# Attention with bias: scores, bias and their maximum in one VectorE pass per head, and the gate's reciprocal on GpSimd

### Which function is being tuned?

```python
# x: (1, 256, 256, 128); 4 heads of 32 channels; gn is a group norm over 32 groups
def attention(x, Wq, Wk, Wv, Wb, Wo, Wg):          # layer 0, rows of x are independent
    q, k, v = (x @ W for W in (Wq, Wk, Wv))         # each (1, 256, 256, 4, 32)
    bias = x @ Wb                                   # (1, 256, 256, 4), shared by all rows
    scores = einsum("bnqhd,bnkhd->bnqkh", q, k) * 128 ** -0.5 + bias[:, None]
    weights = softmax(scores, axis=-2)              # over the keys k
    out = einsum("bnqkh,bnkhd->bnqhd", weights, v)
    return out @ Wo * sigmoid(x @ Wg)

x = x + attention(gn(x), ...)
x = x + selective_scan_block(gn(x), ...)            # layer 1: convolution, a scan in 4 directions, layer norm
```

### What does the change do?

Per block, the addition over all heads and the reduction over all heads become four fused instructions, one per head, each with its maximum as a second output; the score matmuls wait for the maximum instead of the sum. The four reciprocals per tile leave VectorE, and GpSimd computes the same as a power of -1 with a tensor of -1 as second operand. On VectorE the small reciprocal of the sums is placed ahead of the fused instructions, behind their waits.

```diff
@@ -302,6 +302,7 @@
     tiles, BLOCKS = L // T, 4
     KC = N // P
     SCALE = float(C) ** -0.5
+    LOWEST = -3.0e38
 
     sb = lambda name, shape: es.enter_context(nc.sbuf_tensor(f"at_{name}", shape, F32))
     ps = lambda name, shape: es.enter_context(nc.psum_tensor(f"at_{name}", shape, F32))
@@ -318,6 +319,7 @@
     top, low = sb("top", [P, 4, HEADS]), sb("low", [P, 4, HEADS])
     total, inverse = sb("total", [P, 4, HEADS]), sb("inverse", [P, 4, HEADS])
     ones, inverse_wide = sb("ones", [P, HEADS, HD]), sb("inverse_wide", [P, 2, C])
+    minus_ones = sb("minus_ones", [P, P])
     ET = sb("ET", [P, 2, HEADS, KC, P])
     OT, OT_inverse = sb("OT", [P, J, T]), sb("OT_inverse", [P, P])
     gated = sb("gated", [P, T])
@@ -335,8 +337,8 @@
     normed, q_made, k_made, g_made, v_made, out_made = map(
         sem, ("normed", "q_made", "k_made", "g_made", "v_made", "out_made"))
     q_copied, k_copied, g_exp, v_copied = map(sem, ("q_copied", "k_copied", "g_exp", "v_copied"))
-    gate_step, gated_made, x1_made, measured = map(sem, ("gate_step", "gated_made", "x1_made", "measured"))
-    scored, biased, topped, lowered, exped = map(sem, ("scored", "biased", "topped", "lowered", "exped"))
+    gate_summed, gate_inverted, gated_made, x1_made, measured = map(sem, ("gate_summed", "gate_inverted", "gated_made", "x1_made", "measured"))
+    scored, topped, lowered, exped = map(sem, ("scored", "topped", "lowered", "exped"))
     inverse_spread = sem("inverse_spread")
     turned, ET_copied, inverted, inverse_turned, inverse_copied, weighed, OT_made = map(
         sem, ("turned", "ET_copied", "inverted", "inverse_turned", "inverse_copied", "weighed", "OT_made"))
@@ -355,7 +357,7 @@
         for qc in range(KC):
             sp.dma_start(bias[:, qc, :, :],
                          bias_dram.rearrange("h (c q k) -> q c h k", c=KC, k=N)[:, qc, :, :]).then_inc(w_loaded, 16)
-        sp.wait_ge(zeroed, 4)
+        sp.wait_ge(zeroed, 5)
         for row in (0, PAD - 1):
             sp.dma_start(x1_dram[:, row, :], margin[:, :]).then_inc(margin_stored, 16)
 
@@ -392,6 +394,7 @@
         nc.gpsimd.memset(x1[:, :, :, :], 0.0).then_inc(zeroed, 1)
         nc.gpsimd.memset(q[:, :, :, :], 0.0).then_inc(zeroed, 1)
         nc.gpsimd.memset(ones[:, :, :], 1.0).then_inc(zeroed, 1)
+        nc.gpsimd.memset(minus_ones[:, :], -1.0).then_inc(zeroed, 1)
 
         def spread_inverse(t, b):
 
@@ -409,6 +412,12 @@
             wait(pool, measured, t.upto(1, 1 - J))
             nc.gpsimd.tensor_tensor(x1[:, t.j, :, 1:N + 1], gated[:, :].rearrange("c (r p) -> c r p", r=2),
                                     xres[:, t.j, :].rearrange("c (r p) -> c r p", r=2), ALU.add).then_inc(x1_made, 1)
+
+        def invert_gate(t, part):
+            columns = slice(part * P, (part + 1) * P)
+            wait(pool, gate_summed, t.upto(1, 1))
+            nc.gpsimd.tensor_tensor(gate[:, t.j, columns], gate[:, t.j, columns], minus_ones[:, :], ALU.pow)\
+              .then_inc(gate_inverted, 1)
 
         def body(t):
             for b in range(BLOCKS):
@@ -418,10 +427,16 @@
                     spread_inverse(t.moved(-1), BLOCKS - 1)
                 if b == 3 and t.number() != 0:
                     finish(t.moved(-1))
-
-        pool.wait_ge(zeroed, 4)
+                if b == 3:
+                    invert_gate(t, 0)
+                elif t.number() != 0:
+                    invert_gate(t.moved(-1), b + 1)
+
+        pool.wait_ge(zeroed, 5)
         for_tiles(pool, tiles, J, body, alone=2)
         spread_inverse(Tile(tiles // J - 1, J - 1, J), BLOCKS - 1)
+        for part in range(1, T // P):
+            invert_gate(Tile(tiles // J - 1, J - 1, J), part)
         finish(Tile(tiles // J - 1, J - 1, J))
 
     @block.tensor
@@ -458,7 +473,7 @@
             if b == 0:
                 wait(pe, q_copied, t.upto(1, 1))
                 wait(pe, k_copied, t.upto(1, 1))
-            wait(pe, biased, count(t, b - 1))
+            wait(pe, topped, count(t, b - 1))
             q0, k0 = row * N + qc * P, row * N
             for h in range(HEADS):
                 ins = nc.tensor.matmul(S_ps[:, h, :], q[:, t.j, h, q0:q0 + P], k[:, t.j, k0:k0 + N],
@@ -580,7 +595,7 @@
                     exp_g(t)
 
         first, last = Tile(0, 0, J), Tile(tiles // J - 1, J - 1, J)
-        act.wait_ge(zeroed, 4)
+        act.wait_ge(zeroed, 5)
         copy_q(first)
         for_tiles(act, tiles, J, body, alone=2)
         copy_ET(last, BLOCKS - 1)
@@ -605,24 +620,21 @@
             nc.vector.tensor_copy(v[:, t.j, :, :], pr_ps[:, 1, :].rearrange("p (c d) -> p c d", d=C))\
               .then_inc(v_copied, 1)
 
-        def make_gate(t, stage):
-            if stage == 0:
-                wait(dve, g_exp, t.upto(1, 1))
-                nc.vector.tensor_scalar(gate[:, t.j, :], gate[:, t.j, :], 1.0, None, ALU.add).then_inc(gate_step, 1)
-            else:
-                part = slice((stage - 1) * P, stage * P)
-                wait(dve, gate_step, t.upto(1 + T // P, 1))
-                nc.vector.reciprocal(gate[:, t.j, part], gate[:, t.j, part]).then_inc(gate_step, 1)
-
-        def maximum(t, b):
-
+        def add_one(t):
+            wait(dve, g_exp, t.upto(1, 1))
+            nc.vector.tensor_scalar(gate[:, t.j, :], gate[:, t.j, :], 1.0, None, ALU.add).then_inc(gate_summed, 1)
+
+        def may_maximum(t, b):
             wait(dve, scored, count(t, b))
             wait(dve, exped, count(t, b - 2))
             wait(dve, lowered, count(t, b - 4))
-            nc.vector.tensor_tensor(S[:, b % 2, :, :], S_ps[:, :, :], bias[:, b % KC, :, :], ALU.add)\
-              .then_inc(biased, 1)
-            wait(dve, biased, count(t, b))
-            nc.vector.tensor_reduce(top[:, b, :], S[:, b % 2, :, :], AX.X, ALU.max).then_inc(topped, 1)
+
+        def maximum(t, b):
+            for h in range(HEADS):
+                ins = nc.vector.tensor_tensor_reduce(out=S[:, b % 2, h, :], in0=S_ps[:, h, :], in1=bias[:, b % KC, h, :],
+                                                     scale=1.0, scalar=LOWEST, op0=ALU.add, op1=ALU.max,
+                                                     accum_out=top[:, b, h:h + 1])
+            ins.then_inc(topped, 1)
 
         def negate(t, b):
             wait(dve, topped, count(t, b))
@@ -644,7 +656,7 @@
 
         def make_gated(t):
             wait(dve, out_made, t.upto(1, 1))
-            wait(dve, gate_step, t.upto(1 + T // P, 1 + T // P))
+            wait(dve, gate_inverted, t.upto(T // P, T // P))
             wait(dve, x1_made, t.upto(1, 0))
             nc.vector.tensor_tensor(gated[:, :], pr_ps[:, 0, :], gate[:, t.j, :], ALU.mult).then_inc(gated_made, 1)
 
@@ -659,16 +671,16 @@
             for b in range(BLOCKS):
                 if b == 0:
                     copy_v(t)
-                if b < BLOCKS - 1:
-                    maximum(t, b + 1)
-                    negate(t, b + 1)
-                elif after:
-                    maximum(after, 0)
-                    negate(after, 0)
+                ahead = (t, b + 1) if b < BLOCKS - 1 else (after, 0) if after else None
+                if ahead:
+                    may_maximum(*ahead)
                 if b >= 1:
                     invert(t, b - 1)
                 elif before:
                     invert(before, BLOCKS - 1)
+                if ahead:
+                    maximum(*ahead)
+                    negate(*ahead)
                 if b >= 2:
                     make_OT(t, b - 2)
                 elif before:
@@ -677,28 +689,24 @@
                     norm(after)
                 if after and b == 1:
                     copy_k(after)
-                if b < 3 and before:
-                    make_gate(before, b + 2)
                 if b == 2:
-                    make_gate(t, 0)
+                    add_one(t)
                 if b == 0 and before and t.number() != 1:
                     measure(t.moved(-2))
                 if b == 3:
                     if before:
                         make_gated(before)
-                    make_gate(t, 1)
 
         first, last = Tile(0, 0, J), Tile(tiles // J - 1, J - 1, J)
         norm(first)
         copy_k(first)
+        may_maximum(first, 0)
         maximum(first, 0)
         negate(first, 0)
         for_tiles(dve, tiles, J, body, alone=2)
         invert(last, BLOCKS - 1)
         for b in (BLOCKS - 2, BLOCKS - 1):
             make_OT(last, b)
-        for stage in range(2, 5):
-            make_gate(last, stage)
         measure(last.moved(-1))
         make_gated(last)
         measure(last)
```

### What did one profiled run look like?

The page is one execution under the profiler, slowest core; times in us unless marked ns, Lnnn a source line. Parts: engine busy times, 40 slices in busy tenths (PEclk is TensorE's granted clock), DMA queues, the critical chain, the costliest instruction groups (busy, mean ns, idle before and its releaser), DMA issues. The chain is left out here.

```text
span 29764.7 us, 562864 instructions
## 1 busy us (share of the span) xinstructions
PE 24920.1 (84%) x162116; PEld 19486.1 (65%) x162116; DVE 26870.6 (90%) x27371; ACT 25418.4 (85%) x50927; POOL 23476.4 (79%) x10972
## 2 busy tenths in 40 slices
PE   7999778888888888888888888888888888888855
PEld 4666337777777777777777666666666666666644
DVE  6999779999999999999999999999999999999955
ACT  6777359999999999999999999999999999999922
POOL 2111029999999999999999999999999999999933
PEclk8999889999999999999999999999999999999977
DMA  4111433333333333333333333333333333333344
GB/s 158 38 39 39 130 128 114 114 114 114 114 114 114 115 113 114 113 113 113 113 113 117 122 125 122 123 123 121 124 124 124 121 123 122 122 123 122 122 138 137
DMA packets 1633655, 3419.43 MB, mean 115 GB/s; under 512 B 261608, under 2 KB 853992, under 8 KB 1624688
## 3 DMA queue, kind: packets, MB, share of 16 engines
q1 hardware_dynamic: 1609328, 3243.56, 32.3%
q0 software_dynamic: 23552, 168.85, 1.4%
HBM read 2890.26 MB, written 521.67 MB: 115 GB/s over the span
## 5 line engine op out<-in xcount | busy, mean ns | idle before, releaser
L1237 POOL TENSOR_TENSOR sc_hC<-sc_h,sc_Cb 128x1024 f32<-128x1024 f32 x8192 | 19175.1, 2379 | 1371.5 <-DVE sc_h L1387 1369.5
L1387 DVE TENSOR_TENSOR_SCAN sc_h<-sc_dA,sc_h,sc_b_ps 128x512 f32<-128x512 f32 x16256 | 19359.4, 1258 | 192.6 <-issue 100.1
L1321 ACT ACTIVATE sc_bT_s<-sc_duT,sc_BT 128x256 f32<-128x256 f32 x24576 | 10438.4, 499 | 1286.4 <-PE sc_b_ps L1473 1274.8
L1310 ACT ACTIVATE sc_dA<-sc_dt,sc_A 128x512 f32<-128x512 f32 x16384 | 10722.4, 713 | 53.0 <-DVE sc_h L1387 50.9
L1494 PE MATMUL sc_y_ps<-sc_ident,sc_hC 128*128 128x128 f32 x65536 | 9277.8, 293 | 235.4 <-DVE sc_yo L1398 155.7
L1473 PE MATMUL sc_b_ps<-sc_ident,sc_bT_s 128*128 128x128 f32 x49152 | 7477.2, 292 | 1788.4 <-DVE sc_h L1387 1638.5
L1473 PEld LDWEIGHTS sc_b_ps<-sc_ident,sc_bT_s 128*128 128x128 f32 x49152 | 5815.2, 148 | 4531.0 <-DVE sc_h L1387 3311.6
L1494 PEld LDWEIGHTS sc_y_ps<-sc_ident,sc_hC 128*128 128x128 f32 x65536 | 8319.7, 153 | 337.9 <-issue 156.0
L1485 PE MATMUL sc_f_ps<-sc_xd,sc_by_rows 16*128 16x512 f32 x3072 | 1948.5, 717 | 1276.3 <-DVE sc_dt L1357 1275.5
L1373 DVE TENSOR_TENSOR sc_b_ps<-sc_du,sc_f_ps 128x1024 f32<-128x1024 f32 x1536 | 1887.9, 1229 | 333.0 <-issue 125.1
L400 POOL TENSOR_TENSOR at_inverse_wide<-at_inverse,at_ones 128x128 f32<-128x128 f32 x512 | 205.4, 401 | 2073.9 <-DVE at_inverse L634 2073.9
(11 more groups left out here) (157 smaller groups left out, 21696.9 us busy)
## 6 DMA issues: line engine op xcount, KB each, us to landing
sc_Cb<-C_scratch SPq DMA_DIRECT2D x4096, 512.0 KB, 3.6
sc_u<-u_scratch SPq DMA_DIRECT2D x512, 512.0 KB, 3.8
y_scratch<-sc_yo SPq DMA_DIRECT2D x512, 512.0 KB, 3.3
sc_yp<-y_scratch SPq DMA_DIRECT2D x256, 512.0 KB, 4.0
u_scratch<-cv_us POOLq DMA_DIRECT2D x32, 2048.0 KB, 7.1
u_scratch<-cv_uc POOLq DMA_DIRECT2D x32, 2048.0 KB, 6.6
ou_ya<-y_scratch SPq DMA_DIRECT2D x128, 512.0 KB, 4.5
ou_yb<-y_scratch SPq DMA_DIRECT2D x128, 512.0 KB, 5.2
```

What stands on the lines that cost most here:

```text
L1237: nc.gpsimd.tensor_tensor(hC[:, n % NH, :, :], h[:, n, :, :], Cb[:, piece % NC, n % QS, :].unsqueeze(1).to_broadcast([P, 2, T]), ALU.mult)\
L1310: ins = nc.scalar.activation(dA[:, n % ND, half, :], dt[:, tile.j, half, :], ACT.Exp, scale=A[:, tile.k, half, n:n + 1])
L1321: ins = nc.scalar.activation(bT_s[:, (tile.j * PER_S + at) % 2, c, :], duT[:, tile.j, c, :], ACT.Copy, scale=BT[:, tile.j, c, n:n + 1])
L1387: nc.vector.tensor_tensor_scan(tile.along(h[:, n, half, :]), tile.along(dA[:, n % ND, half, :]), tile.along(b_ps[:, n % 2, half, :]), star ...
```

### What were the times without the change?

| | us |
|---|---|
| time before, median of 3 runs (29801.41 to 29816.37) | 29805.52 |
| the profiled execution's own time | 29766.44 |
| its span in the profile | 29764.7 |
| busy over the span: PE / DVE / ACT / POOL | 24920.1 / 26870.6 / 25418.4 / 23476.4 |
| first and last addition of the bias (attention phase) | 393.4 and 2979.6 |
| last product with the gate | 2995.4 |

### What was predicted before the run?

VectorE was taken to bound attention before the change, TensorE after it, if GpSimd's powers hide. 1.1 us less per tile times 128 tiles is 140 us: 29805 - 140 = 29665 us, range 29590 to 31200.

### What happened to the run time?

Change in run time: +27.6%.

The changed kernel takes 38037.36 us (median of 5 runs, 38034.6 to 38051.41), against 29805.52 us before (29797.55 to 29860.45): ratio 1.2758, 95% interval 1.274 to 1.2775. It is 8.23 ms slower. The forecast was 29665 us, with 31200 us as the upper end of the range; both the direction and the size are wrong.

A forecast was written before the change was run, and what follows sets the result against it.

The forecast's parts named there:

- the likeliest case: GpSimd in attention: the power's 1.0 us is mostly a fixed start, so 128 columns cost 2 to 4 us and hide; held weakly.
- the strongest way to be slower: GpSimd power: 0.25 us per column, 32 us per instruction, 131 us per tile, kernel about 44000 us; any slowdown over 0.2%: 0.42.
- The condition the prediction set: GpSimd in attention: with 2.9 us of other work a tile, four powers may take about 4.1 us each before it sets the pace.
- the chances: Whole kernel: faster by over 0.2% 0.50, within 0.2% 0.08, slower by over 0.2% 0.42.
- an in-between price of 0.05 us per column: GpSimd power in attention: at 50 ns a column, about 7 us per power, 31 us a tile, kernel about 31200 us.
- 0.45 us per fused pass: VectorE in attention: estimated price of each of sixteen 256-column passes with readout of the maximum, 7.2 us a tile.
- a tile of 19.2 us: Attention: TensorE's 18.9 us busy plus part of the 1.3 us wait for q, 1.1 us less per tile.
- the term of 140 us: Attention: 1.1 us less per tile, times 128 tiles, saves 140 us.
- VectorE to set the pace: Attention before the change: VectorE, busy 388.5 of 406 us, is the limit, with TensorE following at 377.8.
- shedding part of that wait: TensorE in attention: only part of the 1.3 us a tile its scores wait for ScalarE's q remains in the expected tile.
- TensorE would be the limit after the change to VectorE: Attention: VectorE, needing 15.5 us even at 0.6 us a pass, leaves the path; TensorE's 18.9 us busy is the next limit.
- The scan is untouched.: Scan phase: the change leaves it as it was, so the forecast changes only attention's time.

### Why was the prediction wrong?

**Main cause.** The changed kernel took 38037 us where 29665 were forecast, and is 8.2 ms slower than before, because one GpSimd power of 128 x 128 numbers takes 20.777 us and there are four per tile: 4 x 20.78 + 4 x 0.40 + 1.28 = 86.0 us of GpSimd work, against a tile that took 20.16 us. The tile now takes 86.41 us, 66.25 more, and over 127 tiles that is 8414 us. The first product with the gate, which all four powers of its tile precede, comes 64 us later (at 499.5 us instead of 435.4). Together these are the 8478 us by which attention grew; a faster scan gave back 210. With the power alone, without the fused passes, the kernel took 38057 us; with a product in the power's place, all else equal, 29524 us. It isn't only the gate that comes late: the spreading of the softmax's reciprocals shares GpSimd's queue and stands behind each power, so TensorE idles in every block.

**The price of the power: the step that failed.** The kernel before has one GpSimd power already, on 4 columns in its output phase, which took 1.12 us on average. The prediction took the likeliest case to be that most of the 1.0 us which it costs above an ordinary instruction was a fixed start, so that 128 columns would cost 2 to 4 us and hide in GpSimd's idle time. Measured: 5.43 us at 32 columns and 20.77 us at 128, which is 0.16 us per column and 0.31 us of start; at 4 columns that line gives 0.95 us, and the instruction there has a median of 1.07. So about 0.64 us of the row of 4 columns was price per column already, and no more than 0.4 to 0.5 us of it was a start. One row can't divide itself into a start and a slope, but the other reading, 0.25 us per column, was written down in the prediction as the strongest way to be slower, and gave 44000 us. Measured was two thirds of that price, and 38037 us. The condition the prediction set, about 4.1 us per power before GpSimd sets the pace, was sound: with the power on 32 columns, 5.43 us each, GpSimd had 24.6 us of work per tile and the tile took 25.02 us. It should have set the chances: to fit under it the power would have had to cost at most 0.03 us per column, an eighth of what the row showed if read as slope. The range ended at 31200 us because an in-between price of 0.05 us per column was guessed; no row supported that number.

The Trainium skill, GPSIMD Engine Reference, section 4.1 Engine selection, advises VectorE for elementwise work on a tile and calls GpSimd about twice slower for operations of two inputs. The traces here agree for ordinary operations (GpSimd's sum of 128 x 512 took 1.28 us, VectorE's product of that shape 0.69 us) and show a power far outside that ratio: VectorE's reciprocal of 128 x 128 took 0.94 us, the power 22 times as long.

**What VectorE gives back.** The prediction expected 0.45 us per fused pass and a tile of 19.2 us instead of 20.3. The passes were cheaper than that: they start about 0.34 us apart, the readout of the maximum (83 ns) behind each included, so a block needs 1.43 us where the sum and the reduction took 2.42. The Trainium skill, VectorE: DVE Perf Modes, section Two Vector instructions with no wait between them, has an operation with an accumulator output as two instructions, and the trace agrees: each pass has a readout row of its own. But the tile fell by only 0.33 us, to 19.83, so the term of 140 us was worth 40. The prediction took VectorE to set the pace, since it was the busiest engine by its share. But TensorE was only 11 us per 406 behind it, and its 377.8 busy us together with 25.3 us of its scores waiting for q were 403 of the 406 already. This wait stayed with the fused passes: 1.1 us a tile, where it had been 1.3. The prediction had counted on shedding part of that wait, and had divided 406 us by 20 tiles where they held 20.14. Taking the reciprocals off VectorE on top changed nothing: with the fused passes the kernel took 29524.88 us with them on VectorE, and 29524.29 with a cheap GpSimd instruction in their place. That TensorE would be the limit after the change to VectorE was right; that VectorE was the limit ahead of it was not, since 3.8 us a tile less of VectorE work (19.3 to 15.5) shortened the tile by 0.33.

**"The scan is untouched."** Its code was, its time was not: 23998.8 us before, 23789.3 after. Adding 24 instructions of no use ahead of the attention loop to the kernel before gave the same: scan 23779.2 us, kernel 29565.7 us, ratio 0.9921. In the kernel before, the instruction queue moved 693 packets, in all the altered ones 83 to 85, and VectorE had 225 us of unexplained idle time in the second half of the scan, which vanished. The number of instructions doesn't decide it: with the power alone VectorE ran 512 instructions fewer than before, and the scan took 23804.0 us. So unrelated changes to the code ahead of the scan, longer or shorter, remove the loss, and this effect, not attention, makes up most of what the kernel with the fused passes alone gains (208 of 274 us). The reading that fits is that a loop of the scan's second half fetches code again and again where its instructions lie badly: 631 of the 693 packets fall into 12000 us of that half, against 29 with the 24 instructions added, and each of VectorE's 131 unexplained waits there ends 1.7 to 2.9 us after such a packet started. Which place is a bad one was not tested. The Trainium skill, Runtime: NRT & Kernel Launch, section Instruction fetch mechanics, says that a taken branch whose target is not in the engine's current two blocks of 16 KiB has to fetch it by DMA before going on. The packets and the waits of the kernel before agree with such fetches in a loop; no run here shows the size of a block.

### What carries over to other kernels?

Before work moves to another engine, price the very operation there at two sizes, since a single small row doesn't separate a start from a slope; then compare with the idle time that this engine has per round, and with what else stands in its queue. An engine with the highest busy share can hide a second one just behind it: the gain ends at the second one's busy time plus those of its waits that the change does not touch. And when a phase whose code did not change becomes faster or slower, look at the instruction queue's packets before crediting the change: 24 dummy instructions were worth 0.8% here.

### What was unexpected of the hardware?

- A GpSimd power costs 0.16 us per column of 128 partitions, and hardly varies over the gates of 128 tiles: the 512 powers of 128 columns lay between 20.764 and 20.816 us. A product of the same shape took 0.46 us, 45 times less.
- With TensorE waiting in every block its granted clock in attention was 0.64 of full speed, a mean between its two levels of 1.2 and 2.4 GHz, where it had been 1.00; transposes of 128 columns rose from 278 to 402 ns. Since GpSimd set the pace, this cost nothing here. In the kernel with the power on 32 columns the clock was 0.93.
- The fused add and maximum from PSUM with its readout starts about every 0.34 us for 256 columns, where a quarter of the plain sum alone is 0.30 us: the maximum came almost free.
- Code changed ahead of the scan, and not in it, was worth 195 to 220 us of its 24 ms, with 83 to 85 packets on the instruction queue in place of 693.
